# Expert bias and weight sums of a routed layer: split fp32r operands on the whole array replaced by unsplit fp32 operands on blocks of it

## The chip, the cores and the metric

One core of one Trainium2 chip runs the whole program in one launch. The metric is the device time in microseconds (us), the median of the runs. A run of the profiler gives, beside its own time, a trace of one execution: each engine's instructions with start and duration. PE is TensorE (matrix multiplies; PEld are its weight loads), DVE is VectorE, ACT is ScalarE, POOL is GpSimd, SP the queue that issues the transfers.

## What is computed

The input x has 128 batches, 64 channels and 1024 positions. Each channel is convolved along the positions with its own filter of 1024 taps (built from complex exponentials) plus a skip term, masked by the batch's length, and the result goes through a router with 64 experts, eight of which are kept. This change concerns the last three lines:

```python
logits = jnp.einsum('th,eh->te', flat, router_weight) + router_bias
scores = jax.nn.softmax(logits, axis=-1)
topk_w, topk_idx = jax.lax.top_k(scores, 8)
w_sum = topk_w.sum(axis=-1, keepdims=True)
w_dense = zeros.at[rows, topk_idx].add(topk_w)           # token x 64 experts
bias_mix = jnp.einsum('te,eh->th', w_dense, expert_bias)
out = flat * w_sum + bias_mix                            # and x is added
```

A token is one batch of one channel; `flat` is its 1024 convolved positions. `w_sum` is one number for a token, `bias_mix` is 1024 numbers.

## The kernel before

**Groups.** The 64 channels are taken two at a time, in 32 groups (`G`). A group's tiles hold 8 chunks of 128 positions by 2 channels by 128 batches; so 256 tokens lie along the free axis. All engines run a loop over groups: the first four are written out, the next 24 run as a hardware loop of four groups an iteration (`UNROLL`, with `k` the group's place in it), the last four are written out again, and the very last has an order of its own. What one engine does for one group is spread over three turns of the loop: while PE convolves group g, it computes the logits of group g-1 and the weight sums and bias of group g-2. The order on every engine is written out by hand, and semaphores join the engines.

**Number formats.** The convolution splits each operand in a rounded part and a rest, both in the format fp32r, and adds three products of them (`convolve`, L1166; `terms`, L1177). The logits (`logits`, L1219) take plain fp32 operands: one written matmul then appears in the trace as two recorded instructions. A logits matmul uses 64 of the array's 128 columns, the even chunks' outputs going to PSUM partitions 0 to 63 and the odd ones' to 64 to 127.

**PE's order in a group**, with the lines of the profile: `convolve` of the first channel, first half (L1166) – `logits(g-1)` (L1219) – `weight_sums(g-2)` (L1249) – `bias(g-2, 0)` (L1262, L1264) – `tokens(g-1)`, two transposes (L1228) – `middle` (L1177, twelve matmuls) – `convolve`, second half (L1166, 24 matmuls) – `bias(g-2, 1)` – `odds` (L1177) – `filters_of(g+2)` (L1119) – `weights(g-1)`, two transposes (L1238) – `evens` (L1177).

**The weights.** `kept` times `rsum` gives a token's weights on 64 experts. They are written twice side by side and transposed, so PSUM holds them with the experts on partitions 0 to 63 and again on 64 to 127 (`weight_p`). ACT copies all 128 partitions as rounded fp32r into `weight_t` (L620); DVE then overwrites the partitions 64 to 127 with the rests (`low_weights`, L917). The expert table stands twice on the partitions as well, and is split once, at the start, in `ebt_hi` (ACT, L580) and `ebt_lo` (DVE, L1021). A product over 128 partitions with `ones` gives the weight sums (L1249), and one with `ebt_hi` plus one with `ebt_lo` gives 128 positions of the bias for 256 tokens (L1262, L1264): eight matmuls for a half of a group's positions.

**Who uses them.** DVE multiplies the convolved group by the weight sums (`scale`, L924, semaphore `scaled`) and adds the bias (`mix`, L933, semaphore `mixed`), each in two halves; POOL then adds x (L401), and SP stores. `bias_p` holds one half: `bias(g, half)` waits on `mixed` until the half before it has been read.

**The end.** The last group is taken one channel after the other, with `last_weights`, `last_weight_sum` (L1350), `last_bias` (L1369, L1371, 32 matmuls of 128 tokens in all), `place_x` (L1359), and on DVE `last_low_weights` (L976), `last_scale` (L983) and `last_mix` (L991).

Of the kernel before, what the change touches and what calls it, by code (L numbers as in the profile page):

```python
# [29 lines left out]
ALU = mybir.AluOpType  # L30
# [37 lines left out]
def build(nc, x, x_rev, lens, modes, d_skip, router, router_bias, expert_bias, steps, offsets, l_index,  # L68
          identity, out):
    ctx = ExitStack()  # L70
    with ctx:
# [36 lines left out]
        rbias = sb("rbias", [P, 1])  # L108
        ebt = sb("ebt", [P, L])
        ebt_hi = sb("ebt_hi", [P, L], F32R)  # L110
        ebt_lo = sb("ebt_lo", [P, L], F32R)
        ident = sb("ident", [P, P])
        ones = sb("ones", [P, P], F32R)
        logit_t = sb("logit_t", [P, 2 * B])
# [9 lines left out]
        weight_t = sb("weight_t", [P, 2 * B], F32R)  # L124
        weight_last = sb("weight_last", [P, 2 * B], F32R)
# [100 lines left out]
        weight_hi_ready = sem("weight_hi_ready")  # L226
        weight_t_ready = sem("weight_t_ready")
        expert_hi_ready = sem("expert_hi_ready")
        expert_lo_ready = sem("expert_lo_ready")
# [137 lines left out]
        def _(pool):  # L367
            nc.gpsimd.memset(zeros[:, :], 0.0).then_inc(zeros_made, 1)
            nc.gpsimd.memset(ones[:, :].bitcast(F32), 1.0).then_inc(zeros_made, 1)
            nc.gpsimd.memset(dsk[:, :], 0.0).then_inc(zeros_made, 1)  # L370
# [120 lines left out]
        def _(act):  # L491
# [88 lines left out]
            nc.scalar.activation(ebt_hi[:, :], ebt[:, :], ACT.Copy).then_inc(expert_hi_ready, 1)  # L580
# [3 lines left out]
            def group(g, it, k):  # L584
# [30 lines left out]
                if there(g - 1) and there(g + 1):  # L615
# [4 lines left out]
                    nc.scalar.activation(weight_t[:, :], weight_p, ACT.Copy).then_inc(weight_hi_ready, 1)  # L620
# [15 lines left out]
            def last_weights(j):  # L636
# [3 lines left out]
                  .then_inc(weight_hi_ready, 1)  # L640
# [3 lines left out]
            nc.scalar.activation(weight_t[:, :], weight_p, ACT.Copy).then_inc(weight_hi_ready, 1)  # L644
# [9 lines left out]
        def _(dve):  # L654
# [317 lines left out]
            def last_low_weights(j):  # L972

                cols = slice(j * B, (j + 1) * B)
                dve.wait_ge(weight_hi_ready, G + j)
                nc.vector.tensor_tensor(weight_last[E:P, cols], last_weight_p[j][E:P, :],  # L976
                                        weight_last[E:P, cols].bitcast(F32), ALU.subtract).then_inc(weight_t_ready, 1)

            def last_scale(j, c0, c1):

                dve.wait_ge(wsum_mm, G + j)
# [29 lines left out]
            def group(g, it, k):  # L1011
# [44 lines left out]
                if there(g - 1):  # L1056
                    low_weights(g - 1)
# [397 lines left out]
```

## Time and profile before

| | |
|---|---|
| median of 3 runs | 600.61 us (600.34 to 601.12) |
| the profiled execution, its own time | 600.7 us |
| its span, first to last instruction | 598.6 us |
| granted TensorE clock, mean | 0.997 |
| PE busy | 566.4 us, 95% of the span |
| DVE busy | 474.9 us, 79% |
| ACT busy | 256.2 us, 43% |
| POOL busy | 211.6 us, 35% |

PE starts late, since the filters are first built on the other engines; after some 50 us it is nearly never idle. Matmuls overlap: the record of one lasts longer than its turn, so the turn of an instruction is read from the distance between starts, not from its duration. The span lies 2.1 us below the profiled execution's own time.

### The profile page before, as it was taken

The page shows a single profiled execution, that of the slowest core. Times are in us where ns is not written, and L with a number is a line of the kernel's source. Part 1 is how long each engine was busy: PE and PEld are TensorE (multiplying, and loading weights), DVE is VectorE, ACT ScalarE, POOL GpSimd, SP SyncE. Part 2 cuts the span into 40 slices and gives each one's busy share as a digit, 9 for nine tenths or more (in the row PEclk, how much of TensorE's full clock was granted, in tenths as well). Part 3 has the DMA queues.
Part 4 walks back from the last instruction along what each step waited for, and adds up shares of the span by engine and source line. Part 5 has one row for each costly group of instructions (what it writes and reads, how often), then busy time and mean ns, then how long its engine had stood idle before and what let it go on. Part 6 is the DMA issues. An engine that isn't in the chain of part 4 may idle for free.

```text
span 598.6 us, 11239 instructions
## 1 busy us (share of the span) xinstructions
PE 566.4 (95%) x3675; PEld 485.7 (81%) x3675; DVE 474.9 (79%) x942; ACT 256.2 (43%) x601; POOL 211.6 (35%) x127
## 2 busy tenths in 40 slices
PE   0688999999999999999999999999999999999995
PEld 0567888889888888888888888888888988888884
DVE  7867877888779887798778887798868987776775
ACT  4157433664265623654345632655226533332110
POOL 3300234443342445333343443413453332323424
PEclk9999999999999999999999999999999999999998
DMA  6268899999998999999989999989999999999743
GB/s 225 70 209 287 274 350 359 342 360 342 326 327 304 331 358 359 316 338 325 342 308 342 363 358 330 322 306 336 333 358 317 326 329 353 347 342 345 260 180 141
DMA packets 69784, 186.14 MB, mean 311 GB/s; under 512 B 8708, under 2 KB 40708, under 8 KB 57604
## 3 DMA queue, kind: packets, MB, share of 16 engines
q1 hardware_dynamic: 69764, 185.89, 89.4%
q8 instruction: 11, 0.18, 0.1%
q14 instruction: 9, 0.07, 0.0%
HBM read 151.14 MB, written 34.73 MB: 311 GB/s over the span
## 4 chain that ended last, share of the span: by engine, by line
PE 86%; DVE 7%; DMA 4%; issue 2%; ACT 1%; SPq 0%; DVEq 0%
PE y L1166 33%; PE y L1177 26%; PE bank_t L1219 9%; PE bias_p L1262 5%; PE bias_p L1264 5%; PE bank_s L1119 2%; DVE ph_int L685 2%; DMA us<-in_x_rev 2%; PE bank_s L1249 2%; PE bank_t L1238 2%; DMA toe<-filters 1%; PE bank_t L1228 1%; DVE zs L670 1%; DMA filters<-k_parts 1%; DVE zs L869 1%
## 5 line engine op out<-in xcount | busy, mean ns | idle before, releaser
L401 POOL TENSOR_TENSOR zs<-zs,xs 128x1024 f32<-128x1024 f32 x62 | 148.3, 2392 | 269.0 <-DVE zs L933 205.6
L1166 PE MATMUL y<-u_hi,toe 128*128 128x512 f32 x744 | 200.4, 345 | 0.0
L1166 PEld LDWEIGHTS y<-u_hi,toe 128*128 128x128 f32 x744 | 130.9, 189 | 10.0
L1166 PE MATMUL y<-u_lo,toe 128*128 128x384 f32 (+1 forms) x372 | 128.2, 353 | 0.0
L1177 PE MATMUL y<-u_hi,toe_g 128*128 128x512 f32 x480 | 119.0, 321 | 0.0
L1177 PEld LDWEIGHTS y<-u_hi,toe_g 128*128 128x128 f32 x480 | 85.6, 189 | 4.9
L878 DVE TENSOR_TENSOR zs<-y,mask 128x512 f32<-128x512 f32 x68 | 46.7, 687 | 41.7 <-PE y L1166 41.7
L933 DVE TENSOR_TENSOR zs<-zs,bias_p 128x1024 f32<-128x1024 f32 x62 | 75.3, 1214 | 5.1 <-PE bias_p L1264 5.1
L848 DVE TENSOR_TENSOR u_lo<-us,u_hi 128x2048 fp32r<-128x2048 f32 x32 | 77.3, 2416 | 0.9 <-ACT u_hi L497 0.9
L1177 PE MATMUL y<-u_lo,toe_g 128*128 128x512 f32 x240 | 77.1, 321 | 0.0
L497 ACT ACTIVATE u_hi<-us 128x2048 fp32r<-128x2048 f32 x32 | 61.4, 1917 | 34.9 <-PE y L1177 32.5
L1166 PEld LDWEIGHTS y<-u_lo,toe 128*128 128x128 f32 x372 | 70.1, 188 | 7.5
L924 DVE TENSOR_TENSOR zs<-zs,bank_s 128x1024 f32<-128x1024 f32 x62 | 75.1, 1212 | 0.5 <-PE bank_s L1249 0.5
L411 POOL TENSOR_TENSOR pairs<-us 128x512 f32<-128x512 f32 x30 | 38.4, 1280 | 90.2 <-DVE s_lo L855 90.2
L1219 PE MATMUL bank_t<-zs,rwt 128*64 128x256 f32 x496 | 60.4, 385 | 2.5 <-DVE zs L869 1.3
L560 ACT ACTIVATE k_parts<-bank_s 34x128 fp32r<-34x128 f32 x32 | 8.7, 271 | 124.5 <-DVE bank_s L837 113.4
L1262 PE MATMUL bias_p<-weight_t,ebt_hi 128*128 128x256 f32 x248 | 61.3, 281 | 0.1
L1264 PE MATMUL bias_p<-weight_t,ebt_lo 128*128 128x256 f32 x248 | 61.1, 280 | 0.0
L1177 PE MATMUL y<-s_hi,toe_f 128*128 128x512 f32 (+1 forms) x240 | 60.9, 326 | 0.0
L1219 PEld LDWEIGHTS bank_t<-zs,rwt 128*64 128x64 f32 x496 | 32.9, 136 | 27.7 <-issue 8.8
L1262 PEld LDWEIGHTS bias_p<-weight_t,ebt_hi 128*128 128x128 f32 x248 | 46.7, 188 | 2.0 <-DVE zs L933 0.4
L1264 PEld LDWEIGHTS bias_p<-weight_t,ebt_lo 128*128 128x128 f32 x248 | 46.6, 188 | 1.2
(159 smaller groups left out, 785.2 us busy)
## 6 DMA issues: line engine op xcount, KB each, us to landing
us<-in_x_rev SPq DMA_DIRECT2D x32, 1024.0 KB, 9.1
toe_g<-filters SPq DMA_DIRECT2D x32, 1024.0 KB, 11.4
xs<-in_x SPq DMA_DIRECT2D x32, 1024.0 KB, 11.1
toe<-filters SPq DMA_DIRECT2D x31, 1024.0 KB, 7.1
out_dram<-zs SPq DMA_DIRECT2D x31, 1024.0 KB, 5.8
toe_f<-filters SPq DMA_DIRECT2D x60, 256.0 KB, 9.1
filters<-k_parts SPq DMA_DIRECT2D x32, 34.0 KB
out_dram<-zs SPq DMA_DIRECT2D x2, 512.0 KB, 2.7
```

The lines of the kernel that those rows point to most:

```text
L401: nc.gpsimd.tensor_tensor(zs[k % 4][:, cs, :, :], zs[k % 4][:, cs, :, :], xs[k % 2][:, cs, :, :], ALU.add).then_inc(final, 1)
L411: nc.gpsimd.tensor_tensor(pairs[j][:, :, :], us[k % 2][:, 0::2, j, :], us[k % 2][:, 1::2, j, :], ALU.add).then_inc(s_ready[j], 1)
L497: nc.scalar.activation(u_hi[k % 2][:, :, :, :], us[k % 2][:, :, :, :], ACT.Copy)\
L848: nc.vector.tensor_tensor(u_lo[k % 2][:, :, :, :], us[k % 2][:, :, :, :], u_hi[k % 2][:, :, :, :].bitcast(F32), ALU.subtract)\
L878: nc.vector.tensor_tensor(zs[k][:, cs, j, :], y[j][:, cs, :], mask[:, cs, :], ALU.mult)\
L924: nc.vector.tensor_tensor(zv, zv, wsum_p.unsqueeze(1).broadcast_to([P, HALF, 2 * B]), ALU.mult)\
L933: nc.vector.tensor_tensor(zv, zv, bias_p[:, :, :, :].rearrange("p t q n -> p q t n"), ALU.add)\
L1166: ins = nc.tensor.matmul(y[j][:, lo:hi, :], tiles[k % 2][:, part, d * P:(d + 1) * P], u[:, lo - d:hi - d, j, :], start=(n == 0), stop=(n = ...
L1177: ins = nc.tensor.matmul(into[:, d:HALF, :], tile(part, d), moving[:, 0:HALF - d, :], start=first and n == 0, stop=n == len(work) - 1, ski ...
L1219: ins = nc.tensor.matmul(logit_p[odd * E:(odd + 1) * E, :], rwt[:, 2 * q + odd, :], zs[k % 4][:, 2 * q + odd, :, :], start=(q == 0), stop= ...
L1262: nc.tensor.matmul(bias_p[:, odd, q, :], ebt_hi[:, cols], weight_t[:, :], start=True, stop=False)
L1264: ins = nc.tensor.matmul(bias_p[:, odd, q, :], ebt_lo[:, cols], weight_t[:, :], start=False, stop=True)
```

## The change

The weights and the expert table are no longer split. `weight_t`, `weight_last` and the table `ebt` are plain fp32, and `ebt_hi`, `ebt_lo`, `low_weights`, `last_low_weights` and their semaphores are gone. ACT's copy of the weights signals PE directly. A new constant tile `halves` of 0.5 takes the place of `ones` in the sums, since both copies of the weights are now whole.

A bias matmul now contracts 64 experts and yields 64 positions: with operands on partitions 0 to 63 or 64 to 127, and outputs on PSUM partitions 0 to 63 or 64 to 127, it takes one of four 64x64 blocks of the array. A half still has eight written matmuls; in their order the four blocks take turns, and the two halves of the array's rows write to different PSUM banks. The sums are two matmuls of all 128 rows and 64 columns. The last group's bias is 16 written matmuls for a channel.

The wait on `mixed` is moved, too: for the first half it stands ahead of the weight sums, for the second it stands ahead of the last two of the 24 convolution matmuls that precede the bias.

```diff
@@ -577,7 +575,6 @@
-            nc.scalar.activation(ebt_hi[:, :], ebt[:, :], ACT.Copy).then_inc(expert_hi_ready, 1)
...
-                    nc.scalar.activation(weight_t[:, :], weight_p, ACT.Copy).then_inc(weight_hi_ready, 1)
+                    nc.scalar.activation(weight_t[:, :], weight_p, ACT.Copy).then_inc(weight_t_ready, 1)
@@ -911,12 +908,6 @@
-            def low_weights(g):
-
-                dve.wait_ge(weight_hi_ready, g + 1)
-                nc.vector.tensor_tensor(weight_t[E:P, :], weight_p[E:P, :], weight_t[E:P, :].bitcast(F32),
-                                        ALU.subtract).then_inc(weight_t_ready, 1)
...
-                if isinstance(g, int) and g == 0:
-                    dve.wait_ge(expert_hi_ready, 1)
-                    nc.vector.tensor_tensor(ebt_lo[:, :], ebt[:, :], ebt_hi[:, :].bitcast(F32), ALU.subtract)\
-                      .then_inc(expert_lo_ready, 1)
...
-                if there(g - 1):
-                    low_weights(g - 1)
...
-            last_low_weights(0)
...
-            last_low_weights(1)
@@ -1239,30 +1213,34 @@
+            def bias_free(g, half):
+
+                if not (isinstance(g, int) and g == 0 and half == 0):
+                    pe.wait_ge(mixed, 2 * g + half)
+
             def weight_sums(g):
 
+                bias_free(g, 0)
...
-                nc.tensor.matmul(wsum_p, ones[:, :], weight_t[:, :], start=True, stop=True)\
-                  .then_inc(wsum_mm, 1)
+                for side in range(2):
+                    ins = nc.tensor.matmul(wsum_p[side * E:(side + 1) * E, :], halves[:, 0:E], weight_t[:, :],
+                                           start=True, stop=True)
+                ins.then_inc(wsum_mm, 1)
 
             def bias(g, half):
...
                 for q in range(2):
                     for odd in range(2):
-                        cols = bass.ts(4 * half + 2 * q + odd, P)
-                        nc.tensor.matmul(bias_p[:, odd, q, :], ebt_hi[:, cols], weight_t[:, :],
-                                         start=True, stop=False)
-                        ins = nc.tensor.matmul(bias_p[:, odd, q, :], ebt_lo[:, cols], weight_t[:, :],
-                                               start=False, stop=True)
+                        rows = slice(odd * E, (odd + 1) * E)
+                        for side in range(2):
+                            at = (4 * half + 2 * q + odd) * P + side * E
+                            ins = nc.tensor.matmul(bias_p[side * E:(side + 1) * E, odd, q, :], ebt[rows, at:at + E],
+                                                   weight_t[rows, :], start=True, stop=True)
                 ins.then_inc(bias_mm, 1)
...
                 elif not (isinstance(g, int) and g == 0):
-                    convolve(g, it, k, 0, 1)
+                    if there(g - 2):
+                        convolve(g, it, k, 0, 1, end=22)
+                        bias_free(g - 2, 1)
+                        convolve(g, it, k, 0, 1, begin=22)
+                    else:
+                        convolve(g, it, k, 0, 1)
...
-            def last_bias(j, half):
+            def last_bias(j):
 
                 pe.wait_ge(weight_t_ready, G + j)
                 cols = slice(j * B, (j + 1) * B)
...
+                for n in range(HALF):
+                    for bank in range(2):
+                        rows = slice(bank * E, (bank + 1) * E)
+                        for side in range(2):
+                            at = (HALF * bank + n) * P + side * E
+                            ins = nc.tensor.matmul(y[j][side * E:(side + 1) * E, HALF * bank + n, :],
+                                                   ebt[rows, at:at + E], weight_last[rows, cols], start=(j == 0),
+                                                   stop=True, skip_group_check=(j == 1))
+                ins.then_inc(bias_mm, 1)
```

How it moves instructions, at three places. The first is PE in the hardware loop, from the logits (L1219 before, L1193 after) to the transposes that follow the first half of the bias. A row's line numbers belong to its own kernel, and a row shows the output's shape. Before:

```order
L1212 REGISTER_ALU
L1219 MATMUL bank_t<-zs,rwt 64x256 [waits weight_t_ready,token_ready,z_half]
L1219 MATMUL bank_t<-zs,rwt 64x256 x7
L1245 REGISTER_ALU
L1246 REGISTER_ALU [waits scaled]
L1249 MATMUL bank_s<-weight_t,ones 128x256 [waits weight_t_ready,k_lo_ready]
L1262 MATMUL bias_p<-weight_t,ebt_hi 128x256 [waits mixed]
L1264 MATMUL bias_p<-weight_t,ebt_lo 128x256
```

After:

```order
L1193 MATMUL bank_t<-zs,rwt 64x256 [waits weight_t_ready,token_ready,z_half]
L1193 MATMUL bank_t<-zs,rwt 64x256 x7
L1219 REGISTER_ALU
L1226 REGISTER_ALU [waits scaled,mixed]
L1231 MATMUL bank_s<-weight_t,halves 64x256 [waits weight_t_ready,k_lo_ready]
L1231 MATMUL bank_s<-weight_t,halves 64x256
L1242 MATMUL bias_p<-weight_t,ebt 64x256 x8
L1202 MATMUL bank_t<-ident,logit_t 128x128 [waits logit_t_ready]
```

The sum is now two matmuls of 64 columns, the eight bias matmuls have 64 columns each, and the wait on `mixed` comes ahead of the sum.

The second place is PE in the hardware loop around the second half of the bias, from the last convolution matmuls of 128 to the first matmul of `odds`. After the change:

```order
L1140 MATMUL y<-u_hi,toe 128x128
L1219 REGISTER_ALU
L1140 MATMUL y<-u_lo,toe 128x512 [waits mixed]
L1140 MATMUL y<-u_hi,toe 128x512
L1242 MATMUL bias_p<-weight_t,ebt 64x256 x8
L1151 MATMUL y<-u_hi,toe_g 128x512 [waits copied1,g_loaded1]
L1151 MATMUL y<-u_lo,toe_g 128x512
```

Before, the wait on `mixed` stood on the first of the bias matmuls, and all around it used the whole array; now two convolution matmuls stand behind that wait.

The third place is DVE at the very end, the last channel's work. Before:

```order
L968 TENSOR_TENSOR weight<-kept,rsum 128x128 [waits kept_step]
L991 TENSOR_TENSOR zs<-zs,y 128x4x128 [waits bias_mm,scaled]
L976 TENSOR_TENSOR weight_last<-bank_t,weight_last 64x128 [waits weight_hi_ready]
L991 TENSOR_TENSOR zs<-zs,y 128x4x128 [waits bias_mm,scaled]
L983 TENSOR_TENSOR zs<-zs,bank_t 128x4x128 [waits wsum_mm]
L991 TENSOR_TENSOR zs<-zs,y 128x4x128 [waits bias_mm,scaled]
```

After:

```order
L959 TENSOR_TENSOR weight<-kept,rsum 128x128 [waits kept_step]
L975 TENSOR_TENSOR zs<-zs,y 128x4x128 [waits bias_mm,scaled] x2
L967 TENSOR_TENSOR zs<-zs,bank_t 128x4x128 [waits wsum_mm]
L975 TENSOR_TENSOR zs<-zs,y 128x4x128 [waits bias_mm,scaled]
L967 TENSOR_TENSOR zs<-zs,bank_t 128x4x128 [waits wsum_mm]
L975 TENSOR_TENSOR zs<-zs,y 128x4x128 [waits bias_mm,scaled]
```

The subtraction between two of the final additions is gone, and with it DVE's place in the chain from ACT's copy to PE's last weight sum.

## Rows read from the trace of the kernel before

**Rows 1.** The page: busy time, PE's slices, its granted clock.
```profile
PE 566.4 (95%) x3675; PEld 485.7 (81%) x3675; DVE 474.9 (79%) x942; ACT 256.2 (43%) x601; POOL 211.6 (35%) x127
...
PE   0688999999999999999999999999999999999995
...
PEclk9999999999999999999999999999999999999998
```

**Rows 2.** Waits of PE, the whole span: us in total, times, longest us.
```profile
PE bank_s L1119 <- DVE tab_w L713: 19.7, 1, 19.7
...
PE bank_t L1219 <- DVE zs L869: 1.3, 6, 0.2
```

**Rows 3.** Timeline of PE: start us, us, engine line op out<-in, first bias half.
```profile
305.61 0.40 PE L1166 MATMUL y<-u_hi,toe 128*128 128x512 f32 x1
305.93 1.95 PE L1219 MATMUL bank_t<-zs,rwt 128*64 128x256 f32 x16
307.81 0.39 PE L1249 MATMUL bank_s<-weight_t,ones 128*128 128x256 f32 x1
308.04 0.28 PE L1262 MATMUL bias_p<-weight_t,ebt_hi 128*128 128x256 f32 x1
...
308.98 0.38 PE L1228 MATMUL bank_t<-ident,logit_t 128*128 128x128 f32 x2
309.11 0.48 PE L1177 MATMUL y<-s_hi,toe_f 128*128 128x512 f32 x1
```

**Rows 4.** The same timeline, cut after 0.1 us and after 0.3 us of the logits.
```profile
305.93 0.44 PE L1219 MATMUL bank_t<-zs,rwt 128*64 128x256 f32 x2
305.93 0.65 PE L1219 MATMUL bank_t<-zs,rwt 128*64 128x256 f32 x4
```

**Rows 5.** The same timeline, second bias half.
```profile
298.27 0.39 PE L1166 MATMUL y<-u_hi,toe 128*128 128x512 f32 x1
298.50 0.28 PE L1262 MATMUL bias_p<-weight_t,ebt_hi 128*128 128x256 f32 x1
...
299.44 0.39 PE L1177 MATMUL y<-u_hi,toe_g 128*128 128x512 f32 x1
299.67 0.39 PE L1177 MATMUL y<-u_lo,toe_g 128*128 128x512 f32 x1
```

**Rows 6.** The same timeline, transposes between narrow matmuls and a convolution.
```profile
301.73 0.44 PE L1238 MATMUL bank_t<-ident,weight 128*128 128x128 f32 x2
301.93 0.47 PE L1177 MATMUL y<-u_hi,toe_g 128*128 128x512 f32 x1
```

**Rows 7.** Timeline, DVE and PE's weight loads: a group that builds filter tables.
```profile
279.63 1.21 DVE L933 TENSOR_TENSOR zs<-zs,bias_p 128x1024 f32<-128x1024 f32 x1
...
280.67 0.19 PEld L1166 LDWEIGHTS y<-u_lo,toe 128*128 128x128 f32 x1
...
281.01 0.19 PEld L1262 LDWEIGHTS bias_p<-weight_t,ebt_hi 128*128 128x128 f32 x1
```

**Rows 8.** Groups by line and shape: xcount | busy us, mean ns | idle before.
```profile
L917 DVE TENSOR_TENSOR weight_t<-bank_t,weight_t 64x256 fp32r<-64x256 f32 x31 | 13.3, 428 | 17.3 <-ACT weight_t L620 15.4 <-ACT weight_t L644 1.7
...
L1021 DVE TENSOR_TENSOR ebt_lo<-ebt,ebt_hi 128x1024 fp32r<-128x1024 f32 x1 | 1.2, 1217 | 0.0
```

**Rows 9.** The chain that ended last, around the table's split: start us, us, what.
```profile
37.99 9.60 DMA us<-in_x_rev
```

**Rows 10.** The chain that ended last, its last part.
```profile
587.39 0.33 PE bank_t L1335
...
589.46 1.77 PE y L1359 x4
591.37 0.29 ACT weight_last L639
...
591.68 0.04 DVE weight_last L976
```

**Rows 11.** Timeline of PE: the same matmul as in rows 5, one loop turn later.
```profile
367.87 0.28 PE L1262 MATMUL bias_p<-weight_t,ebt_hi 128*128 128x256 f32 x1
```

More of the change, by code:

```diff
@@ L109, in build @@
         ebt = sb("ebt", [P, L])
-        ebt_hi = sb("ebt_hi", [P, L], F32R)
-        ebt_lo = sb("ebt_lo", [P, L], F32R)
         ident = sb("ident", [P, P])
         ones = sb("ones", [P, P], F32R)
+        halves = sb("halves", [P, E])
         logit_t = sb("logit_t", [P, 2 * B])
@@ L369, in _ @@
             nc.gpsimd.memset(ones[:, :].bitcast(F32), 1.0).then_inc(zeros_made, 1)
+            nc.gpsimd.memset(halves[:, :], 0.5)
             nc.gpsimd.memset(dsk[:, :], 0.0).then_inc(zeros_made, 1)
@@ L1075, in _ @@
             weigh(G - 2)
-            low_weights(G - 2)
             masked(*last, 0, 1)
@@ L1349, in last_weight_sum @@
                 pe.wait_ge(weight_t_ready, G + j)
-                nc.tensor.matmul(last_wsum_p[j], ones[:, :], weight_last[:, j * B:(j + 1) * B], start=True, stop=True)\
-                  .then_inc(wsum_mm, 1)
+                for side in range(2):
+                    ins = nc.tensor.matmul(last_wsum_p[j][side * E:(side + 1) * E, :], halves[:, 0:E],
+                                           weight_last[:, j * B:(j + 1) * B], start=True, stop=True)
+                ins.then_inc(wsum_mm, 1)
             def place_x():
@@ L1359, in place_x @@
                     ins = nc.tensor.matmul(y[1][:, cs, :], ident[:, :], xs[(G - 1) % 2][:, cs, 1, :], start=True,
-                                           stop=False)
+                                           stop=True)
                 ins.then_inc(x_placed, 1)
-            def last_bias(j, half):
+            def last_bias(j):
                 pe.wait_ge(weight_t_ready, G + j)
                 cols = slice(j * B, (j + 1) * B)
-                chunks = range(half * HALF, (half + 1) * HALF)
-                for n, c in enumerate(chunks):
-                    nc.tensor.matmul(y[j][:, c, :], ebt_hi[:, bass.ts(c, P)], weight_last[:, cols],
-                                     start=(j == 0 and n == 0), stop=False)
-                    ins = nc.tensor.matmul(y[j][:, c, :], ebt_lo[:, bass.ts(c, P)], weight_last[:, cols],
-                                           start=False, stop=(n == HALF - 1))
-                if j or half:
-                    ins.then_inc(bias_mm, 1)
+                for n in range(HALF):
+                    for bank in range(2):
+                        rows = slice(bank * E, (bank + 1) * E)
+                        for side in range(2):
+                            at = (HALF * bank + n) * P + side * E
[3 more added lines that the diff above has]
+                ins.then_inc(bias_mm, 1)
             last = (G - 1, G // UNROLL - 1, UNROLL - 1)
@@ L1380, in _ @@
             convolve(*last, 0, 0, begin=6)
+            bias_free(G - 3, 1)
             logits(G - 2, UNROLL - 2)
@@ L1391, in _ @@
             convolve(*last, 1, 1, end=3)
+            bias_free(G - 2, 1)
             last_tokens(0)
@@ L1398, in _ @@
             last_tokens(1)
-            last_bias(0, 0)
-            last_bias(0, 1)
+            last_bias(0)
             place_x()
@@ L1403, in _ @@
             last_weight_sum(1)
-            last_bias(1, 1)
-            last_bias(1, 0)
+            last_bias(1)
 def kernel(x, itok_B_78_3631, L0_cond_log_dt, L0_cond_C, L0_cond_log_A_real, L0_cond_A_imag, L0_cond_D,
```

22 lines of the change are left out of this document (5 added, 17 removed).

## Prediction

> **What bounds the kernel now.** I read the page first. PE is busy for 95% of the span, and after the first two of 40 slices every slice of it reads 8 or 9 tenths or more, while DVE has 79% [rows 1]. Then I read who waits. PE's longest wait, 19.7 us, is one wait at the start for the filter tables. Among its waits after that the highest is a line with six waits and 1.3 us in total [rows 2]. So in the stretch where nearly all the time lies, PE waits for nobody. What is added to PE's own sequence is added to the time, and what is taken from DVE or ACT brings nothing unless it stands in the chain at the end. The clock is granted in full from end to end [rows 1], so that its level does not enter.
>
> The question is then what PE spends per group on sums and bias. I read it from the distances between starts in the timeline.
>
> **What a bias half costs now.** The second half of the bias begins at 298.50 and the next convolution at 299.44: 0.94 us for eight matmuls, 0.12 each [rows 5]. It goes in and out without a gap, since the 512-wide matmul before it takes 0.23 us (298.27 to 298.50) and so does the one after it (299.44 to 299.67). The first half with the weight sum ahead of it goes from 307.81 to 308.98, 1.17 us; the sum's turn is 0.23 us of it [rows 3].
>
> **What a block matmul costs.** The nearest row is the logits: plain fp32, 256 tokens wide, 64 columns of the array, two column halves in turn. Eight written matmuls are 16 records. The first two cover 0.44 us together and the first four 0.65 us [rows 4]: the second pair adds 0.21 us. So two run side by side, and a pair takes a step: (1.95 - 0.44) / 7 = 0.216 us for the seven steps that follow the first pair [rows 3, 4]. The eight bias matmuls of a half are again 16 records, but they have four blocks of the array to themselves, with two PSUM banks. I take it that four records run side by side, because two column halves do so here and nothing in the row shows a limit at two (two different inputs of 128 partitions are streamed at once, as much data as four of 64). So a half takes 4 steps of 0.216 = **0.86 us**. If row halves did not run side by side, it would be 8 steps, 1.73 us. These are the two ends; the middle is among the rivals.
>
> **What it costs to change the shape.** The logits also show this. Their 8 steps are 1.73 us, yet from their start to the next instruction are 1.88 us (305.93 to 307.81). The 512-wide matmul before them takes 0.32 us instead of 0.23. The sum behind them takes 0.23 us instead of the 0.12 of its neighbours [rows 3]. Together 0.15 + 0.09 + 0.11 = **0.35 us** for a visit to the 64-column shape and back; about half of it on each side. The weight load of the new shape does not start before the array has run out, as it does otherwise. The transposes at L1238, which also follow narrow matmuls, take 0.20 us (301.73 to 301.93) where those at L1228 take 0.13 (308.98 to 309.11) [rows 3, 6].
>
> The Trainium skill, TensorEngine Tiling (Array Packing), Key Properties, says that changing the tiling mode, not just the tile, drains the engine. The rows agree with it, at 0.35 us for a visit. By that page's promise for four 64x64 tiles alone, without this rule, the change would look like a small gain on the bias; with the rule it is a loss.
>
> **The sum, second half of the bias.** Before it stood between full-array matmuls without a gap; now it is a visit of its own: 0.86 + 0.35 - 0.94 = **+0.27 us** a group.
>
> **The sum, first half with the weight sums.** From the logits' start to the next convolution are now 3.18 us (305.93 to 309.11) [rows 3]. After: logits 1.73 with 0.05 for the first load; the weight sum, now two fp32 matmuls in the same shape as the logits, 2 steps = 0.43; the change from column halves to four blocks 0.15; bias 0.86; the way back 0.10; the transposes 0.20. That is 3.52 us, **+0.34 us** a group. (The sum grows by 0.31 alone; the visit's way out, which the logits paid before, is only moved behind the bias.)
>
> There are 31 groups of both: 31 x 0.61 = **+18.9 us**.
>
> **The moved wait.** In the groups that build filter tables DVE ends the addition that frees `bias_p` at 279.63 + 1.21 = 280.84; the weight load of the matmul that now stands behind the wait was issued at 280.67, that of the bias at 281.01 [rows 7]. Now the former waits until about 280.9, some 0.22 us. Such a group comes once in four, 7 times: **+1.5 us**. Behind the waiting instruction on PE are the last two convolution matmuls and then all else; DVE's next mask waits for them. DVE starts that sequence on PE's transposes, so a slower PE shifts both and doesn't widen the gap. Ends: 0 if the signal comes before PE needs it, 0.4 a group (2.8) if loads are no longer drawn ahead. In the other groups DVE has no tables to make ahead of that addition, and the wait costs nothing.
>
> **What goes from DVE and ACT.** `low_weights`, 31 x 0.43 us, had DVE idle ahead of it for 17.3 us in waits for ACT, and nobody on PE waited for it [rows 2, 8]. It is hidden by PE's convolution between two uses of the weights; I cost it at 0. The split of the table is 1.2 us on DVE once [rows 8] and a copy on ACT ahead of it; it ends before 43 us, and the chain that ended last is in a transfer of x for 9.60 us from 37.99 on [rows 9], so 0; at best 1 us.
>
> **The end.** Here PE, ACT and DVE wait in turn [rows 10]. `last_bias` of channel 0 lies between 587.39 and 589.46, some 1.8 us for 16 matmuls of 128 tokens. In blocks it would be 8 steps of about 0.11 with a visit, some 1.25: -0.6. Then between ACT's copy (591.37 + 0.28) and the weight sum 0.3 us of DVE's subtraction go. But the final addition waits for all 32 block records, where it waited for half of them, and gives some back. In the last groups the first change comes in other surroundings, part of it beside waits. I take -1.0 us, with ends 0 and -2.
>
> **Total.** 18.9 + 1.5 - 1.0 = +19.4 us. The profiled execution took 600.7 us, 2.1 above its span; the median is 600.61, so I add to that: 600.6 + 19.4 = **620.0 us**. Bounds of the main case: a visit measured at 0.30 to 0.40 us and the change from column halves to blocks between 0 and 0.2 give 12 to 23 for the 18.9; with the waits and the end 612 to 627.
>
> **Rivals.**
>
> *Row halves overlap only in part* (chance 0.10). The two passes of one fp32 matmul go to the same block, and a next matmul may have to wait for the second; or four streams run slower than two. One more step of 0.216 us per half gives 62 x 0.216 = +13.4: 633 us. For it: no row here shows row halves. Against: the logits' first two records already start together, so the passes don't hold up the other block.
>
> The Trainium skill, TensorE: Matmul & The Clock Gate, Measured speedup vs the span model, gives 3.07 times for four row tiles instead of 4. By that figure, an estimate from the page, a half would be longer by 0.26 us and the time about 636. No row here can tell.
>
> *Two at a time, as in the logits* (0.05). 8 steps a half, 62 x 0.86 = +53.6: 674 us.
>
> *Changing the shape is free* (0.05). The gaps around the logits could belong to the semaphores that they wait for, and not to the shape. Then the second half gives 0.86 - 0.94 = -0.08, the first 0.43 + 0.86 - 1.17 = +0.12: 31 x 0.04 = +1.2, with the wait and the end +1.7, or nothing: 601 to 602 us. Against: the bias at 298.50 waits for semaphores too and has no gap.
>
> *Faster: the block form streams at full rate* (0.06). fp32 takes two passes of two cycles per token (0.216 us for 256). If in blocks, with half the rows and half the columns idle for each matmul, a step took one cycle per token, a half would be 0.43 us: 62 x 0.43 = -26.7, in all 593 us. The point from which it decides is a half of 0.55 us, (19.4 / 62 = 0.31 less than 0.86). For it: only that the form isn't in the trace. Against: L1359, fp32 on the whole array, needs 1.77 us for four records of 512 [rows 10], the same 0.22 per 256 as on half the columns; the rate doesn't depend on how much of the array is used.
>
> **How the numbers follow.** Main case 0.74 (612 to 627), the others as given. Predicted is the main case, 620.0. Outside of 612 to 634 lie free changes, the faster case and two at a time, 0.16, and a few hundredths of the main case's ends; so the range is 612 to 634. A measurement can tell about 0.2%, 1.2 us. Slower by over that: 0.74 + 0.10 + 0.05 + half of the free case = 0.91. Within it: 0.02. Faster: 0.06 and a hundredth for an end that gains more than the rest costs: 0.07.
>
> **What would show it.** In the profile after: a bias half in starts 0.86 us long (1.08 or 1.73 for the rivals, 0.43 for the fast one); a 512-wide matmul of 0.32 instead of 0.23 on both sides of it; two fp32 sums of 0.43 us; a PE busy share still at 95% with a longer span; the period of a loop turn of four groups longer by 4 x 0.61 + 0.2 = 2.6 us than its 69.37 (298.50 to 367.87) [rows 5, 11]; in every fourth group a convolution matmul that DVE's addition releases. The prediction is wrong if the blocks' step is other than 0.22, or if the gaps beside the logits don't appear beside the bias.

## The result, and the profile after

The changed kernel takes 619.99 us in the median (619.65 to 620.48, 4 runs); the kernel before, beside it, 600.68 us (600.34 to 601.12). The ratio is 1.0322, with a 95% interval of 1.0304 to 1.0340: slower by 19.3 us. The profiled execution has a span of 618.1 us where the one before had 598.6, a difference of 19.5.

The page of the changed kernel answers to [rows 1]: busy time of the engines, PE's 40 slices, the granted clock.

```profile
PE 586.1 (95%) x4302; PEld 458.5 (74%) x4302; DVE 460.5 (75%) x908; ACT 255.4 (41%) x600; POOL 211.5 (34%) x128
...
PE   0688999999999999999999999999999999999995
...
PEclk9999999999999999999999999999999999999999
```

PE is as full as before over a longer span: 19.7 us more of PE's time, 19.5 us more of span, at the same granted clock (0.998 for 0.997). DVE lost 14.4 us of work, and its share fell from 79% to 75%; the span did not fall with it.

Now PE's timeline in a group whose table work disturbs nothing, for [rows 3] and [rows 5] (columns as there):

```profile
296.78 0.39 PE L1140 MATMUL y<-u_hi,toe 128*128 128x512 f32 x1
297.10 1.95 PE L1193 MATMUL bank_t<-zs,rwt 128*64 128x256 f32 x16
298.88 0.60 PE L1231 MATMUL bank_s<-weight_t,halves 128*64 128x256 f32 x4
299.41 1.09 PE L1242 MATMUL bias_p<-weight_t,ebt 64*64 64x256 f32 x16
300.43 0.44 PE L1202 MATMUL bank_t<-ident,logit_t 128*128 128x128 f32 x2
300.62 0.48 PE L1151 MATMUL y<-s_hi,toe_f 128*128 128x512 f32 x1
...
307.05 0.40 PE L1140 MATMUL y<-u_hi,toe 128*128 128x512 f32 x1
307.37 1.09 PE L1242 MATMUL bias_p<-weight_t,ebt 64*64 64x256 f32 x16
308.40 0.50 PE L1151 MATMUL y<-u_hi,toe_g 128*128 128x512 f32 x1
308.73 0.39 PE L1151 MATMUL y<-u_lo,toe_g 128*128 128x512 f32 x1
```

From the logits to the next convolution: 300.62 - 297.10 = 3.52 us, where it was 3.18. In the second half of the bias, the matmul before it takes 307.37 - 307.05 = 0.32 us instead of 0.23, the bias 308.40 - 307.37 = 1.03 instead of 0.94, the matmul behind it 0.33 instead of 0.23: +0.28 us. The same block cut after its first 0.02 us and after 0.3 us, for [rows 4]:

```profile
307.37 0.45 PE L1242 MATMUL bias_p<-weight_t,ebt 64*64 64x256 f32 x4
307.37 0.66 PE L1242 MATMUL bias_p<-weight_t,ebt 64*64 64x256 f32 x8
```

Four records cover 0.45 us and eight 0.66: four run side by side, and a step of four takes 0.21, exactly the time of a step of two in the logits.

### The profile page after: what moved, and what is told of

It reads as the page before. It is cut to its first block, busy times and chain, and to the rows that moved or that the text cites. A ratio compares the mean times of both kernels' runs of the same rounds, so it can differ in the third digit from the quotient of the medians.

```text
span 618.1 us, 12491 instructions
## 1 busy us (share of the span) xinstructions
PE 586.1 (95%) x4302; PEld 458.5 (74%) x4302; DVE 460.5 (75%) x908; ACT 255.4 (41%) x600; POOL 211.5 (34%) x128
## 4 chain that ended last, share of the span: by engine, by line
PE 91%; DVE 4%; DMA 2%; ACT 2%; issue 1%; SPq 0%; DVEq 0%; ACTq 0%
PE y L1140 34%; PE y L1151 28%; PE bias_p L1242 10%; PE bank_t L1193 9%; PE bank_s L1231 2%; PE bank_t L1202 2%; PE bank_t L1212 2%; PE bank_s L1093 2%; DMA toe<-filters 1%; DVE zs L667 1%; DVE zs L661 1%; DVE zs L664 0%; DMA md<-in_modes 0%; DVE ph L684 0%; PE y L1115 0%
## 5 line engine op out<-in xcount | busy, mean ns | idle before, releaser
L1151 PE MATMUL y<-u_hi,toe_g 128*128 128x512 f32 x480 | 122.3, 327 | 0.0
L1242 PE MATMUL bias_p<-weight_t,ebt 64*64 64x256 f32 x992 | 67.9, 389 | 0.0
L1193 PE MATMUL bank_t<-zs,rwt 128*64 128x256 f32 x496 | 60.4, 385 | 1.6 <-DVE zs L875 1.2
L1242 PEld LDWEIGHTS bias_p<-weight_t,ebt 64*64 64x64 f32 x992 | 31.8, 132 | 30.9 <-issue 23.1
L1193 PEld LDWEIGHTS bank_t<-zs,rwt 128*64 128x64 f32 x496 | 32.9, 136 | 26.2 <-issue 10.3
L597 ACT ACTIVATE escore<-token,neg_max 128x64 f32<-128x64 f32 x62 | 21.1, 340 | 66.1 <-DVE neg_max L893 66.1
L1151 PEld LDWEIGHTS y<-u_lo,toe_g 128*128 128x128 f32 x240 | 45.2, 188 | 2.7
```

Source lines behind the costliest of these rows:

```text
L597: ins = nc.scalar.activation(escore[:, j, :], token[:, j, :], ACT.Exp, bias=neg_max[:, j:j + 1], accum_out=esum[:, j:j + 1])
L1151: ins = nc.tensor.matmul(into[:, d:HALF, :], tile(part, d), moving[:, 0:HALF - d, :], start=first and n == 0, stop=n == len(work) - 1, ski ...
L1193: ins = nc.tensor.matmul(logit_p[odd * E:(odd + 1) * E, :], rwt[:, 2 * q + odd, :], zs[k % 4][:, 2 * q + odd, :, :], start=(q == 0), stop= ...
L1242: ins = nc.tensor.matmul(bias_p[side * E:(side + 1) * E, odd, q, :], ebt[rows, at:at + E], weight_t[rows, :], start=True, stop=True)
```

## A ledger by stages

The experiments below are read with one measure: the distances between the first logits record, the first record of the first bias half, and that of the second half, in PE's timeline, for groups in which PE waits for nobody. A group's time is the sum of the three. The first two columns can be checked in the rows above (299.41 - 297.10 = 2.31, 307.37 - 299.41 = 7.96); the numbers are means over the groups.

| kernel | logits to first half | first to second half | second half to next logits | a group |
|---|---|---|---|---|
| before | 2.103 | 7.723 | 7.433 | 17.26 |
| changed | 2.309 | 7.967 | 7.624 | 17.90 |
| before, sum in halves | 2.309 | 7.844 | 7.427 | 17.58 |
| before, one more matmul, whole array | 2.102 | 7.724 | 7.627 | 17.45 |
| before, one more matmul, 64 columns | 2.102 | 7.821 | 7.777 | 17.70 |
| changed, sum on the whole array | 2.507 | 7.976 | 7.624 | 18.11 |
| changed, bias in column halves | 2.209 | 8.773 | 8.477 | 19.46 |
| changed, rows apart | 2.309 | 7.980 | 7.638 | 17.93 |

The change costs 0.206 + 0.244 + 0.191 = 0.64 us a group, 31 x 0.64 = 19.8 us.

## Experiments

**Theory**: the loss is the visits to another shape of the array, plus the sum's second pair of passes; the block matmuls themselves are a little cheaper than what they replace. **Rivals**: the gaps belong to semaphore waits or to the number format; the row halves gain nothing or depend on the order; the moved wait is the loss.

### Is there a price of the shape alone?

One more fp32 matmul is added to the kernel before, ahead of the second bias half, once on the whole array (the control) and once on 64 columns. Nothing else differs between the two.

```diff
             def bias(g, half):
...
+                if half:
+                    nc.tensor.matmul(bias_p[0:P, 0, 0, 0:64], ident[:, 0:P], ident[:, 0:64], start=True, stop=True)
```

(in the second kernel `0:E` instead of `0:P`.)

> The kernel before with one more fp32 matmul (the identity by 64 of its columns) ahead of the second half of the bias in each of 31 groups, on the whole array; its output is overwritten by the bias. Two records with loads of 128 columns, 0.12 us each: +0.23 x 31 = +7: 608. It is the control of the next one.

> The same as the control, but the added fp32 matmul uses 64 of the array's 128 columns. Theory A (a visit to another shape costs 0.35 to 0.38 us beside its steps, whatever the work): two records of 64 tokens 0.06 us each and the visit, +0.48 x 31 = +15: 616. Rival B (no cost of shape): two records with loads of 64 columns, +0.12 x 31 = +3.7: 604.4, below the control.

Measured: 607.18 us for the whole array (ratio 1.0110, 1.0093 to 1.0127; before beside it 600.86), 614.07 us for 64 columns (1.0222, 1.0205 to 1.0239). The smaller matmul costs 6.9 us more. PE's timeline of the second:

```profile
304.08 0.40 PE L1166 MATMUL y<-u_hi,toe 128*128 128x512 f32 x1
304.41 0.33 PE L1260 MATMUL bias_p<-ident 128*64 128x64 f32 x2
304.67 0.38 PE L1264 MATMUL bias_p<-weight_t,ebt_hi 128*128 128x256 f32 x1
304.89 0.28 PE L1266 MATMUL bias_p<-weight_t,ebt_lo 128*128 128x256 f32 x1
```

The matmul ahead takes 0.33 us, not 0.23; the two records of 64 tokens 0.26; the first bias matmul behind 0.22, not 0.12. In the ledger the group grows by 0.44 us, against 0.19 with the control. So the smaller matmul costs 0.25 us a group more than the larger one, and that is shown without any assumption. The visit itself costs more than this difference, since the control's two records need 0.19 us for themselves. By my estimate the two small ones need 0.11 (0.216 x 64 / 256 = 0.055 us for each, from the rate of the logits), which leaves 0.33 us for the visit; I had 0.35 from the logits. So the gaps are the shape's: the semaphores and the fp32 format are the same in both kernels. Both runs came a little under what was expected: the control (607 for 608), since its matmul costs 0.19 and not 0.23 us; the other (614 for 616), since the group grows by 0.44 and not 0.48 us.

### The sum alone, and the sum in another shape

```diff
             def weight_sums(g):
...
-                nc.tensor.matmul(wsum_p, ones[:, :], weight_t[:, :], start=True, stop=True)\
-                  .then_inc(wsum_mm, 1)
+                for side in range(2):
+                    ins = nc.tensor.matmul(wsum_p[side * E:(side + 1) * E, :], ones[:, 0:E].bitcast(F32),
+                                           weight_t[:, :].bitcast(F32), start=True, stop=True)
+                ins.then_inc(wsum_mm, 1)
```

> The kernel before with only the weight sum changed: two fp32 matmuls of 64 columns instead of one fp32r matmul of the whole array, in the shape of the logits ahead of them. It prices one part of the change alone. From the logits' last pair to the second bias matmul: before 0.31 + 0.22 + 0.12, now 0.21 + 0.22 + 0.31 + 0.22: +0.31 us x 31 = +9.7: 610.3. If a shape change costs nothing beyond its steps: 31 x 0.20 = 606.9.

Measured: 611.35 us, ratio 1.0182 (1.0165 to 1.0198). The ledger gives 0.206 + 0.121 - 0.006 = 0.32 us a group for 0.31 expected, 10.0 us; the rest lies in the last groups, where the sum stands between convolution matmuls and makes a visit of its own. So half of the loss of 0.64 us a group is the sum in fp32, and half, 17.90 - 17.58 = 0.32, is the bias.

Next the changed kernel, with the sum as one fp32 matmul of the whole array, as many steps as the two of 64 columns:

```diff
-        halves = sb("halves", [P, E])
+        halves = sb("halves", [P, P])
...
-                for side in range(2):
-                    ins = nc.tensor.matmul(wsum_p[side * E:(side + 1) * E, :], halves[:, 0:E], weight_t[:, :],
-                                           start=True, stop=True)
-                ins.then_inc(wsum_mm, 1)
+                nc.tensor.matmul(wsum_p, halves[:, :], weight_t[:, :], start=True, stop=True).then_inc(wsum_mm, 1)
```

> The changed kernel with the weight sum as one fp32 matmul on the whole array (two passes of 0.216 us, as long as the two 64-column matmuls). Theory A (gaps come from changing the array's shape): one more change in each group, column halves to whole array to blocks instead of column halves to blocks, 0.15 to 0.2 us x 29: +4.5 to 6, 624.5 to 626. Rival B (gaps belong to the semaphore waits or to the number format): 620.

Measured: 625.74 us, ratio 1.0422 (1.0405 to 1.0439). Its timeline, to be held against the rows of the changed kernel above:

```profile
299.66 1.95 PE L1193 MATMUL bank_t<-zs,rwt 128*64 128x256 f32 x16
301.54 0.70 PE L1230 MATMUL bank_s<-weight_t,halves 128*128 128x256 f32 x2
302.17 1.09 PE L1239 MATMUL bias_p<-weight_t,ebt 64*64 64x256 f32 x16
```

The logits now take 1.88 us until the sum and the sum 0.63 until the bias; in the changed kernel it is 1.78 and 0.53. With the same work, one more change of shape costs 2 x 0.10 us, 0.198 in the ledger.

### Do the row halves work side by side, and does the order matter?

The bias on two column halves of all 128 rows; ACT's copy halves the weights, so the output is the same.

```diff
-                    nc.scalar.activation(weight_t[:, :], weight_p, ACT.Copy).then_inc(weight_t_ready, 1)
+                    nc.scalar.activation(weight_t[:, :], weight_p, ACT.Copy, scale=0.5).then_inc(weight_t_ready, 1)
...
-                            ins = nc.tensor.matmul(bias_p[side * E:(side + 1) * E, odd, q, :], ebt[rows, at:at + E],
-                                                   weight_t[rows, :], start=True, stop=True)
+                            ins = nc.tensor.matmul(bias_p[side * E:(side + 1) * E, odd, q, :], ebt[:, at:at + E],
+                                                   weight_t[:, :], start=True, stop=True)
```

> The changed kernel with the bias on two 128x64 column halves: all 128 rows are contracted, so both copies of the weights are added, and ACT's copy scales them by 0.5; the sums use 1.0 instead of 0.5. The output is the same. Theory A (four records side by side in blocks, two in column halves; changing between column halves and blocks costs 0.1 to 0.15): a half is 8 steps instead of 4, 62 x 0.86 = +53.6, less 31 x 0.14 = 4.3 and less 31 x 0.02 in the second half: 668 to 670. Rival B (row halves gain nothing): about 616.

Measured: 669.23 us, ratio 1.1149 (1.1131 to 1.1166). The rival of the prediction with two at a time is this kernel. Its second half:

```profile
328.16 1.95 PE L1241 MATMUL bias_p<-weight_t,ebt 128*64 128x256 f32 x16
330.04 0.50 PE L1151 MATMUL y<-u_hi,toe_g 128*128 128x512 f32 x1
```

1.88 us instead of 1.03 from the bias to the next convolution: the row halves save 0.85 us a half, in 62 halves. The first column of the ledger falls by 0.10 (2.309 to 2.209), since logits, sum and bias now have one shape.

Then the order of the blocks: the four matmuls on the upper rows first, then the four on the lower ones.

```diff
-                for q in range(2):
-                    for odd in range(2):
+                for odd in range(2):
+                    for q in range(2):
```

> The changed kernel with the eight bias matmuls of a half in another order: four on the upper 64 rows of the array first, then four on the lower ones, so that neighbours take turns between two blocks only. Theory A (a block matmul starts in the order of the program as soon as its own block is free; four side by side need neighbours on four blocks): a half takes up to 8 steps of 0.216 instead of 4, +53 us: 673. Rival B (PE looks far enough ahead to start the lower rows' matmuls beside the upper ones'): 620. Between them if it looks ahead only a little.

Measured: 621.14 us, ratio 1.0338 (1.0320 to 1.0355), and the interval holds the changed kernel's 1.0322. The bias block of this kernel, cut after its first 0.02 us and after 0.06 us:

```profile
299.39 0.43 PE L1242 MATMUL bias_p<-weight_t,ebt 64*64 64x256 f32 x2
299.39 0.46 PE L1242 MATMUL bias_p<-weight_t,ebt 64*64 64x256 f32 x4
```

Four records run at once here too, though the first four written matmuls use two blocks only. In the changed kernel all four have started after 0.02 us, here two have, so the other order did reach PE. Wherever the order leaves no doubt (two column halves in the logits, four blocks in the changed kernel) no more than one record a block runs at once. If that holds here, PE has started work on the lower rows ahead of what stands before it in the program for the upper ones. The records don't name the block, so this is inferred from their number and from the nearly unchanged length, and not shown. The price is 0.013 us a half in the ledger. My theory A fell here: neighbours need not take turns.

### The moved wait

The wait was moved by one matmul in one direction and by six in the other.

```diff
-                        convolve(g, it, k, 0, 1, end=22)
+                        convolve(g, it, k, 0, 1, end=23)
                         bias_free(g - 2, 1)
-                        convolve(g, it, k, 0, 1, begin=22)
+                        convolve(g, it, k, 0, 1, begin=23)
```

(and 16 in the other kernel.)

> The changed kernel with the wait on mixed in front of the last convolution matmul, not of the last two. Theory A (the moved wait holds PE for 0.21 us in the seven groups that build tables, since DVE's addition ends just then): the last matmul's load is drawn at +0.11 us behind the other's, so about 0.1 us less is lost in each, 7 x 0.1 = 0.7 us: 619.3. Rival B (the wait costs nothing, the delay comes from elsewhere): 620.0.

> The changed kernel with the wait on mixed six matmuls earlier (in front of the last eight of 24), 0.65 us earlier on PE. Theory A: in the seven groups with tables DVE's addition ends 0.65 us too late more, +4.6 us: 624.6, and none in the others, where DVE is 2.4 us ahead. Rival B: 620.0.

Measured: 618.27 us for one later (ratio 1.0285, 1.0268 to 1.0302) and 624.58 us for six earlier (1.0397, 1.0380 to 1.0415). In the changed kernel a group with tables has 8.191 us from the first to the second half, the others 7.967; with the wait one later it has 7.965, with the wait six earlier 8.88. In the last, PE's timeline names who released it:

```profile
289.73 0.34 PE L1140 MATMUL y<-u_hi,toe 128*128 128x384 f32 x1
290.73 0.38 PE L1140 MATMUL y<-u_hi,toe 128*128 128x256 f32 x1 [0.66 <-DVE zs L924]
```

So the wait did cost 0.22 us in each of seven groups, 1.6 us. One matmul later all of it is gone, not half as I expected (618.27 us for 619.3). The weight load that waits there has slack: in the kernel before it was issued at 280.78, and its matmul started at 281.01, 0.23 us later. With the wait ahead of it, it comes at the latest moment that this case shows to be harmless:

```profile
288.48 0.19 PEld L1140 LDWEIGHTS y<-u_hi,toe 128*128 128x128 f32 x1
```

Its matmul starts at 288.60, 0.28 us behind the one before it, as in a group without a wait. So a load 0.12 us ahead of its matmul was still in time.

### What became of a loss of the kernel before

The turn of four groups grew by 379.18 - 307.37 - 69.37 = 2.44 us, though 4 x 0.64 + 0.22 = 2.78 were added. The changed kernel's row for [rows 11]:

```profile
379.18 0.45 PE L1242 MATMUL bias_p<-weight_t,ebt 64*64 64x256 f32 x4
```

Something was given back. In the kernel before, the group that reduces the phases of the next tables has 7.73 us in the third column of the ledger instead of 7.43. This happens in six groups, as in [rows 2], 0.29 us each; the expectations below speak of seven groups and 0.25 to 0.28 us. In the changed kernel that group has 7.62 like the others. DVE's timeline of the kernel before in that group, and the logits that wait for it:

```profile
249.39 0.69 DVE L863 TENSOR_TENSOR zs<-y,mask 128x512 f32<-128x512 f32 x1 [0.57 <-PE y L1177]
...
250.06 1.64 DVE L685 TENSOR_SCALAR ph_int<-ph 128x768 f32<-128x768 f32 x1
251.74 0.96 DVE L687 TENSOR_TENSOR ph<-ph,ph_int 128x768 f32<-128x768 f32 x1
252.73 0.43 DVE L917 TENSOR_TENSOR weight_t<-bank_t,weight_t 64x256 fp32r<-64x256 f32 x1
253.19 0.28 DVE L842 TENSOR_TENSOR k_parts<-bank_s,k_parts 34x128 fp32r<-34x128 f32 x1
253.39 0.67 DVE L869 SCALAR_TENSOR_TENSOR zs<-y,mask 128x512 f32<-128x512 f32 x1
...
254.12 0.44 PE L1219 MATMUL bank_t<-zs,rwt 128*64 128x256 f32 x2 [0.22 <-DVE zs L869]
```

And the changed kernel's:

```profile
256.65 0.69 DVE L860 TENSOR_TENSOR zs<-y,mask 128x512 f32<-128x512 f32 x1 [0.75 <-PE y L1151]
...
257.32 1.46 DVE L682 TENSOR_SCALAR ph_int<-ph 128x768 f32<-128x768 f32 x1
...
259.90 0.67 DVE L866 SCALAR_TENSOR_TENSOR zs<-y,mask 128x512 f32<-128x512 f32 x1
...
261.07 1.95 PE L1193 MATMUL bank_t<-zs,rwt 128*64 128x256 f32 x16
```

From the start of this work to the end of the last mask (L869, L866) DVE needs 253.39 + 0.67 - 249.39 = 4.67 us before and 3.92 after: 0.46 less for the subtraction with its start, 0.18 for a shorter phase step, the rest small gaps. PE needs 261.07 - 256.65 = 4.42 us from the same start to the logits.

The phase step (L685, L682) is the longest piece, and the traces show what it runs beside. POOL adds x at the same time, before and after the change:

```profile
248.90 2.38 POOL L401 TENSOR_TENSOR zs<-zs,xs 128x1024 f32<-128x1024 f32 x1 [2.32 <-DVE zs L933]
...
255.98 2.39 POOL L399 TENSOR_TENSOR zs<-zs,xs 128x1024 f32<-128x1024 f32 x1 [2.43 <-DVE zs L924]
```

In both kernels the phase step ends 0.41 to 0.42 us after POOL's addition, wherever it started: 251.70 against 251.28, 258.78 against 258.37. Where POOL is idle, the same step of 128x768 takes 0.56 us. Read so, DVE is held up for 0.9 to 1.1 us by POOL's addition, and the step is 0.18 us shorter in the changed kernel because it starts 1.34 us into that addition instead of 1.16. No run moved POOL's work alone, so this is read from the times and not tested.

To see whether DVE's work is the cause, I first put a subtraction of nearly that length back.

```diff
+                if there(g - 1):
+                    dve.wait_ge(weight_t_ready, g)
+                    nc.vector.tensor_tensor(filler[:, :, :], mask[:, 0:2, :], mask[:, 2:4, :], ALU.subtract)
                 if there(g + 2):
                     split_filter(g + 2)
```

> The changed kernel with one DVE subtraction of 128x256 put back where low_weights stood (it waits for the same copy of the weights, and nobody waits for it). In the kernel before, one group in four lost some 0.3 us on PE ahead of the logits, waiting for DVE's last mask; after the change that loss is gone, seven times, 2.1 us in all. Theory A: it is gone because DVE no longer does the subtraction; then it comes back here: 620.0 + 2 = 622. Rival B: it is gone because PE itself is slower and gives DVE time; then nothing changes: 620.0.

Measured: 620.50 us, ratio 1.0330 (1.0313 to 1.0347), and 7.624 us in the third column for that group: nothing came back. Taken alone this speaks for rival B. But B falls by other runs: with the sum in halves or an added matmul PE is slower by 0.2 to 0.4 us a group, and the loss stays (7.73 for 7.43; 7.95 for 7.63; 8.10 for 7.78). So neither theory held as I had put it. The filler takes 0.34 us from start to start, not 0.46, and the phase step stayed at 1.46: DVE needs 4.25 us, less than PE's 4.42. A larger filler, `mask[:, 0:6, :]` and `mask[:, 2:8, :]`, takes 0.87 us:

> The first filler (start to start 0.34 us on DVE) left the time at 620.5: neither did PE lose anything ahead of the logits, nor is that yet explained, since slower PEs in the other kernels (the sum in halves, the added matmuls) kept the loss of the kernel before. Theory C: it is a race between DVE's queue from L860 to the last mask (4.25 us with that filler, 3.92 without, 4.67 in the kernel before) and PE's path to the logits (4.43 us); the first filler was too short to lose it. With this filler, 128x768, about 0.88 us start to start, DVE needs 4.8: PE loses 0.4 us in one group of four, 7 x 0.4 = +2.8: 622.8. If the race isn't it: 620.5 still.

Measured: 622.76 us, ratio 1.0369 (1.0353 to 1.0386), and PE's timeline has the wait again, in this group alone:

```profile
262.13 0.44 PE L1197 MATMUL bank_t<-zs,rwt 128*64 128x256 f32 x2 [0.35 <-DVE zs L867]
```

DVE now needs 4.78 us, and the third column has 8.045 us for 7.624 in six groups. So it is a race of DVE's queue against PE's path, with a threshold: 3.92 and 4.25 us on DVE cost nothing, 4.67 and 4.78 us cost 0.29 and 0.42. This also says how to win in the kernel before, by taking work out from ahead of the last mask. First, one exchange:

```diff
-                if there(g + 2):
-                    split_filter(g + 2)
                 if paired(g):
                     masked_evens(g, k, 1)
...
+                if there(g + 2):
+                    split_filter(g + 2)
```

> The kernel before with one exchange on DVE: the last mask of a group (for which the logits wait) ahead of split_filter, not behind it. It shows whether the loss of 0.3 us in one group of four of the kernel before stands in DVE's queue. Theory A: it goes, 7 x 0.28 = 2 us: 598.7. Rival B (the later filter parts hold up PE or the filter's transfer instead): 600.7 or more.

Measured: 599.58 us beside 600.76, ratio 0.9981 (0.9972 to 0.9990), 1.2 us won of the 2 expected. That group has 7.54 us instead of 7.73: work of 0.20 us from start to start was moved, and 0.19 of the 0.29 won. The loss did stand in DVE's queue, but this piece was too short to end it. Then the whole phase work instead:

```diff
-                if tables_next and k == 0:
-                    reduce_phases(it + 1, 0, HB, *steady, steps=(0, 1))
                 if there(g - 1):
                     low_weights(g - 1)
...
                     masked(g, it, k, 1, 1)
+                if tables_next and k == 0:
+                    reduce_phases(it + 1, 0, HB, *steady, steps=(0, 1))
```

> The kernel before with the two phase steps (2.6 us of DVE in one group of four) behind the last mask of the group instead of ahead of it. By theory C the whole loss of 0.25 us goes, 7 x 0.25 = 1.8 us: 598.9 against 600.7, a ratio of 0.997. If the later phases hold up ACT's sines or the rest u_lo that PE's next convolution needs: 601 or more.

Measured: 598.92 us beside 600.73, ratio 0.9967 (0.9955 to 0.9980). All groups of the loop now have 7.433 us in the third column. The phase step, no longer beside POOL's addition, is short:

```profile
252.97 0.55 DVE L685 TENSOR_SCALAR ph_int<-ph 128x768 f32<-128x768 f32 x1
```

This kernel has the lowest median of all, and its interval lies below that of the kernel before and of the changed one. It keeps the split operands.

## Why the prediction was right

The forecast was 620.0 us and the median is 619.99. The mechanism was right in its main terms, but an agreement that close is luck: one term was missed and two were mis-sized. Here they are one by one.

**PE is the bound.** Right. The span grew by PE's added time, and of 14 us less work on DVE only the 1.8 us below came back.

**Four records side by side, 0.86 us a half.** Right: steps of 0.21 us for four records. The column-halves kernel shows the other end at 669.23 us; the rival with two at a time gave 674, since it forgot that this form saves a change of shape.

**A visit to another shape, 0.35 us.** Right in cause, shown by the pair of added matmuls (0.25 us between them, 0.33 by the estimate) and by the sum on the whole array. The term for the second half was +0.27 us, the rows show +0.28; for the first half +0.34, and 3.52 us was met to the hundredth. The ledger has 0.64 for my 0.61, since in thousandths the same rows give +0.350 and +0.291. 31 groups give 19.8 us instead of 18.9.

**The moved wait, +1.5 us.** Right: seven times 0.22 us, 1.6 us.

**The subtraction on DVE, cost 0.** Wrong, and the forecast had no term for it. I read that no one on PE waited for `low_weights` and stopped there. It stood in DVE's queue ahead of the last mask, which the logits wait for, and in the group with phase work that queue was the later one. The row was there, `PE bank_t L1219 <- DVE zs L869: 1.3, 6, 0.2` [rows 2]; I took its 1.3 us as proof that PE waits for nobody. In the ledger it is 0.29 us in each of six groups: 1.8 us that the change gave back. That DVE's shorter queue did it is shown by the two fillers and the two orders of the kernel before. Of the 0.75 us by which it is shorter, 0.46 is the subtraction; 4.67 - 0.46 = 4.21 us is already less than PE's 4.42.

**The end, -1.0 us.** Right in sign, wrong in size. From the last group's first transpose to the end of DVE's last addition it was 595.36 - 587.39 = 7.97 us and is now 7.37, the last row of DVE's timeline being

```profile
612.87 0.69 DVE L975 TENSOR_TENSOR zs<-zs,y 128x512 f32<-128x512 f32 x1 [0.44 <-PE y L1357]
...
614.18 0.69 DVE L975 TENSOR_TENSOR zs<-zs,y 128x512 f32<-128x512 f32 x1
```

(the transpose is at 607.50), so -0.6 us. The gains came as foreseen: from the transpose to the end of the bias of channel 0 it is 0.7 us less, and from ACT's copy to the last weight sum 0.3 less. But the final addition waits 0.44 us for the bias records, more than I took, and gives part of it back. For the three groups ahead of the end, in two of which the sum stands between convolution matmuls, the change costs 0.5 us more than 0.64 a group. Another 0.2 us lies ahead of the first logits, where the profiled executions of these kernels differ by more than that; it need not be the change's.

**The sum.** In the span: 19.8 for the visits and the sum, 1.5 for the wait, -1.8 given back, +0.5 and -0.6 at the end, +0.2 at the start, together 19.6 for 19.5 measured. The forecast had 18.9 + 1.5 - 1.0. The mis-sized terms, +0.9 for the visits and +1.1 for the start and the end, and the unseen -1.8 cancel to 0.2 us. Had the errors of only one sign been there, the forecast would have been some 2 us off.

**The rivals.** Partial overlap (633, or 636 by the estimate beside it) and full rate (593) are refuted by the step of 0.21 us for four records; two at a time (674) by four records at once; the free change of shape (601 to 602) by the added matmuls.

## What to carry to other kernels

Packing the small fp32 matmuls into four blocks of the array gave the full factor of four here, but each visit to a block form between full-array matmuls cost about a third of a microsecond for going there and back. Put the packed work together, or make it long enough. When an instruction is taken out of a queue, ask not who waits for its result, but who waits for what stands behind it in the queue, and in which of the loop's groups. A small wait that recurs in one group of four can be a race with a threshold: its worth is read from the two paths' lengths, and an edit that stays on one side of the threshold shows nothing, as the first filler did.

## What the runs showed that I had not expected

The order of matmuls on different row halves hardly mattered: with neighbours on the same two blocks, PE still has four records at work, and a half is only 0.013 us longer. The Trainium skill, TensorE: Matmul & The Clock Gate, The mechanism (in Part 3), says that matmuls start and end strictly in program order; by the reading above the trace of this kernel does not agree, since in that order work for the lower rows could not start in the first 0.06 us. The blocks of the records are inferred, so this is not proven.

A semaphore wait in front of a matmul holds back its weight load, and this cost nothing as long as the load came 0.12 us ahead of the matmul: placed one 0.28 us turn later, a wait that had cost 0.22 us was gone in full.

A DVE step of 128x768 took 1.64 us where POOL's addition ran beside it and 0.56 where POOL was idle. So the queue that lost the race in the kernel before was long by both, the subtraction and this overlap. With the step at 0.56 us it would by my estimate have needed 4.67 - 1.08 = 3.59 us, less than PE's 4.42, with the subtraction still in it; no run tried that.
